# Softmax attention of the second layer from tile 15 down to tile 0, with the first expert's network for one group of four tiles between its passes

**Profile.** One profiled execution on the slowest core, in us unless ns is written; L12 is line 12 of the kernel. 1 busy time (PEld: TensorE's weight loads), 2 busy tenths in 40 slices (PEclk: granted clock), 3 DMA queues, 4 the chain that ended last, 5 costly groups with the idle time before them and its releaser, 6 DMA issues.

```text
span 2303.2 us, 34431 instructions; the slowest of 8 cores (2286.8 to 2303.2 us)
## 1 busy us (share of the span) xinstructions
PE 2076.8 (90%) x11906; PEld 1045.8 (45%) x11906; DVE 1116.7 (48%) x1887; ACT 769.3 (33%) x1146; POOL 325.1 (14%) x729
## 2 busy tenths in 40 slices
PE   5997798999999985699986679999999999999996
PEld 2544354444444432366653444444444444444442
DVE  4465766666666657677755652222222222222255
ACT  3466664433333321455515663111111111111122
POOL 3200433100000034434310110000000000000033
PEclk9999899999999997699998989999999999999998
DMA  9447954522222284400007004222222222221134
GB/s 214 62 136 212 281 177 139 119 73 74 74 74 74 65 92 99 75 38 38 32 16 110 1 2 73 37 38 37 37 37 37 37 37 37 37 43 31 37 112 144
DMA packets 91324, 177.95 MB, mean 77 GB/s; under 512 B 31596, under 2 KB 36756, under 8 KB 91156
## 3 DMA queue, kind: packets, MB, share of 16 engines
q0 software_dynamic: 57200, 66.67, 16.8%
q1 hardware_dynamic: 33956, 109.08, 15.3%
HBM read 199.88 MB, written 25.17 MB: 98 GB/s over the span
## 4 chain that ended last, share of the span: by engine, by line
PE 78%; DVE 6%; issue 5%; DMA 4%; ACT 4%; POOL 2%; DVEq 0%; POOLq 0%; ACTq 0%; SPq 0%
PE ps_m L1033 18%; PE ps_h L665 9%; PE ps_i5a L954 9%; PE ps_i5b L954 9%; PE ps_y L695 9%; PE ps_pj L720 6%; PE ps_o L587 2%; PE ps_s L561 2%; PE ps_om L938 2%; PE ps_qkv L433 2%; PE ps_qkv L481 2%; DMA wv_b<-L_attn_W_qkv 1%; DVE bst L1053 1%; PE ps_w L624 1%; PE ps_qkv L463 1%
## 5 line engine op out<-in xcount | busy, mean ns | idle before, releaser
L1494 DVE SCALAR_TENSOR_TENSOR X<-ps_m,rw_tm,X 128x512 f32<-128x512 f32 x256 | 190.9, 750 | 651.0 <-PE ps_m L1033 651.0
L1033 PE MATMUL ps_m<-w2b,hm 128*128 128x512 bf16 x2048 | 447.6, 379 | 1.9 <-DVE X L1494 1.9
L1033 PEld LDWEIGHTS ps_m<-w2b,hm 128*128 128x128 bf16 x2048 | 200.1, 98 | 244.3 <-issue 3.3
L695 PE MATMUL ps_y<-w2c,hf 128*128 128x512 bf16 x1024 | 232.7, 385 | 25.2 <-DVE X L1276 25.2
L1742 ACT ACTIVATE hm<-ps_i5a 128x1024 bf16<-128x1024 f32 x64 | 65.6, 1025 | 536.0 <-PE ps_i5a L954 536.0
L954 PE MATMUL ps_i5a<-q_fm,w1b 128*128 128x512 bf16 x1024 | 237.6, 386 | 7.6 <-ACT hm L1742 7.6
L665 PE MATMUL ps_h<-q_fm,w1c 128*128 128x512 bf16 x1024 | 238.3, 385 | 1.4 <-ACT w1c L1614 1.4
L954 PE MATMUL ps_i5b<-q_fm,w1b 128*128 128x512 bf16 x1024 | 231.4, 379 | 1.7 <-ACT hm L1742 1.7
L1276 DVE TENSOR_TENSOR X<-X,ps_y 128x512 f32<-128x512 f32 x224 | 152.5, 687 | 127.5 <-PE ps_y L695 127.3
L1636 ACT ACTIVATE hf<-ps_h,b_pp 128x512 bf16<-128x512 f32 x128 | 88.2, 689 | 327.6 <-PE ps_h L665 327.5
L720 PE MATMUL ps_pj<-wqkv,n1b 128*128 128x384 bf16 x1024 | 183.7, 328 | 9.1 <-DVE v_tm L1304 5.8
(11 more groups left out here) (321 smaller groups left out, 2399.7 us busy)
## 6 DMA issues: line engine op xcount, KB each, us to landing
wabs<-L_ffn_W SPq DMA_DIRECT2D x64, 512.0 KB, 5.4
tw<-L_ffn_W SPq DMA_DIRECT2D x64, 512.0 KB, 3.9
w1b<-L_ffn_w POOLq DMA_DIRECT2D x8, 2048.0 KB, 15.4
w2b<-L_ffn_w POOLq DMA_DIRECT2D x8, 2048.0 KB, 15.2
xs<-L_attn_x SPq DMA_DIRECT2D x8, 1024.0 KB, 11.9
xin<-L_attn_x POOLq DMA_DIRECT2D x16, 512.0 KB, 7.1
x_sc<-xin POOLq DMA_DIRECT2D x16, 512.0 KB, 6.3
xr<-x_sc SPq DMA_DIRECT2D x16, 512.0 KB, 4.6
```

The source lines that it names most:

```text
L695: ins = t.matmul(ps_y[k % 3][:], hf[n % 2][:, ic * 512 + u * 128:ic * 512 + (u + 1) * 128], w2c[c % 2][:, ic * 1024 + half * 512:ic * 1024 ...
L1033: ins = t.matmul(ps_m5[k % 4][:], hm[n % 2][:, ic * 512 + u * 128:ic * 512 + (u + 1) * 128], w2b[:, o + ic * 1024 + half * 512:o + ic * 10 ...
L1494: v.scalar_tensor_tensor(dd, ps_m5[k % 4][:], rw2_tm[:, i * 8 + e:i * 8 + e + 1], dd, ALU.mult, ALU.add).then_inc(s_mev, 1)
```

**Starting point.**

| what | value |
|---|---|
| time, median of 3 runs | 2301.88 us (2301.31 to 2302.03) |
| the profiled execution's own time | 2304.73 us |
| span of its slowest core (core 7) | 2303.2 us; cores 2286.8 to 2303.2 |
| TensorE busy over the span | 2076.8 us, 90% |
| VectorE, ScalarE, GpSimd busy | 1116.7, 769.3, 325.1 us |
| TensorE busy at 1225 to 1240, 1240 to 1255, 1255 to 1270 us | 12.90, 11.13, 12.04 of 15 us; clock 0.91, 1.00, 1.00 |
| TensorE busy at 1270 to 1285, 1285 to 1300, 1300 to 1315 us | 8.56, 11.95, 10.86 of 15 us; clock 0.80, 0.98, 1.00 |
| TensorE busy at 1315 to 1330, 1330 to 1345, 1345 to 1360 us | 9.03, 12.06, 11.01 of 15 us; clock 0.78, 1.00, 1.00 |
| TensorE busy at 1405 to 1420 us, the expert network | 13.62 of 15 us; clock 1.00 |
| longest TensorE waits, 1195 to 1420 us | 19.7 us for ScalarE's copy of transposed probabilities, 12.5 us for the gate's logits, 9.5 us for the load of `op_b` |

**Computes.**

```python
q = jnp.einsum('btc,ech,bte->bth', n1, q_proj, rw)          # k, v likewise
scores = jnp.where(causal, jnp.einsum('bth,bsh->bts', q, k) * scale, -jnp.inf)
attn = jnp.einsum('bts,bsh->bth', jax.nn.softmax(scores, axis=-1), v)
attn_out = jnp.einsum('bth,ehc,bte->btc', attn, o_proj, rw)
hs = x + attn_out
n2 = _layernorm(hs, ln2_w, ln2_b)
rw2 = _gating(n2.reshape(b * t, c), moe_sim, moe_gates, MIN_MOE).reshape(b, t, -1)
inter = jax.nn.gelu(jnp.einsum('btc,eci->btei', n2, w1), approximate=False)
moe_out = jnp.einsum('btei,eic,bte->btc', inter, w2, rw2)
return hs + moe_out
```

**Modification.** The tiles run from 15 down to 0 (`i = 15 - j`), in all engines and in the gate. The first four units take the groups in the order 3, 2, 1, 0. Unit 0 (tiles 12 to 15) is done whole inside the attention: iterations 8 to 11 hold one quarter of its inner part each, iterations 12 to 15 two of its eight outer pieces each, one half before the transposes of the probabilities and one half behind the output projection. Its inner results have one PSUM buffer (`ps_i5[1]`, in banks that the narrower scores leave free) and its Gelu stands at the end of ScalarE's iteration. Unit 1's inner part takes the place of unit 0's in iterations 17 to 20; the main loop starts at unit 2.

```diff
-    hm = [at("hm%d" % k, [128, 8 * 512], BF16, WS + 8192 * k) for k in range(2)]
+    hm_buf = [at("hm%d" % k, [128, 8 * 512], BF16, (ABS0, WS, WS + 8192)[k]) for k in range(3)]
...
+    def inner_psum(n, ipr):
+        return ps_i5[1 if n == 0 else ipr % 2]
+    def outer_psum(k):
+        return ps_mf[k % 2] if k < 8 else ps_m5[k % 4]
...
         def moe_inner_part(n, ipr):
             k = 4 * n + ipr
             if k % 16 == 0:
+                t.wait_ge(s_mw1[n // 4 % 2], 16 * (n // 8 + 1))
+            if n == 0:
+                if ipr == 0:
+                    t.wait_ge(s_e7, 4)
+                    t.wait_ge(s_ex, 8)
+                else:
+                    t.wait_ge(s_mg, k)
+            else:
                 t.wait_ge(s_mg, k - 1)
...
+            moe_inner_half(n, ipr, 0)
...
+        def moe_outer_unit(k):
+            n, u, half = k // 8, k % 8 // 2, k % 2
...
+                t.wait_ge(s_mg, 4 * (n + 1))
+            if 2 <= k < 8:
+                t.wait_ge(s_mev, k - 1)
...
         for it in range(NT + 5):
             if it < NT:
-                i = it
+                i = 15 - it
...
+            if 8 <= it < 12:
+                moe_inner_part(0, it - 8)
+            elif 12 <= it < 16:
+                moe_outer_unit(2 * (it - 12))
+            j = it - 1
+            if 0 <= j < NT:
+                pt_block(j, 0)
             if 0 <= it - 3 < NT:
                 o_proj(it - 3, 0)
+            if 0 <= j < NT and ngrp[15 - j] == 2:
+                pt_block(j, 1)
             if 0 <= it - 3 < NT:
                 o_proj(it - 3, 1)
+            if 8 <= it < 12:
+                moe_inner_half(0, it - 8, 1)
+            elif 12 <= it < 16:
+                moe_outer_unit(2 * (it - 12) + 1)
...
             if it > NT:
-                moe_inner_part(0, it - NT - 1)
+                moe_inner_part(1, it - NT - 1)
+                moe_inner_half(1, it - NT - 1, 1)
...
-        for n in range(1, 32):
+        for n in range(2, 32):
...
     VectorE, iterations 12 to 15:
+            if 12 <= it < 16:
+                moe_add(2 * (it - 12))
...
+            if 12 <= it < 16:
+                moe_add(2 * (it - 12) + 1)
...
     ScalarE, end of the iteration, behind the eviction of ps_n2m and the gate's exponential:
+            if 8 <= it < 12:
+                moe_gelu(0, it - 8)
             if it > NT:
-                moe_gelu(0, it - NT - 1)
+                moe_gelu(1, it - NT - 1)
```

More of the change, by code:

```diff
@@ L275, in build @@
     with ExitStack() as z:
-        ps_i5 = [ps(z, "ps_i5%s" % nm, [128, 1024], F32) for nm in "ab"]
+        ps_i5 = [ps(z, "ps_i5a", [128, 1024], F32)]
+        with ExitStack() as y:
+            ps_mf = [ps(y, "ps_mf%d" % k, [128, 512], F32) for k in range(2)]
+        ps_i5.append(ps(z, "ps_i5b", [128, 1024], F32))
         ps_m5 = [ps(z, "ps_m5%d" % k, [128, 512], F32) for k in range(4)]
@@ L383, in gate_no, with moe_group, hm @@
     def gate_no(mi, t0):
-        return t0 // 2 if mi == 0 else 8 + t0 // 4
+        return t0 // 2 if mi == 0 else 8 + (12 - t0) // 4
+    cmoa = [sum(ngrp[15 - x] for x in range(j)) for j in range(NT + 1)]
+    def moe_group(n):
+        return 3 - n if n < 4 else n % 4
+    def hm(n):
+        return hm_buf[n if n < 2 else 2 - n % 2]
+    def inner_psum(n, ipr):
+        return ps_i5[1 if n == 0 else ipr % 2]
+    def outer_psum(k):
+        return ps_mf[k % 2] if k < 8 else ps_m5[k % 4]
     def grid(tl, t0, n):
@@ L915, in n2_tok, with pt_block, o_proj @@
             return lambda cc: act_fm[:, cc * T + i * 128:cc * T + (i + 1) * 128]
-        def pt_block(i, bg):
-            n = cgrp[i] + bg
-            j0, j1 = bg * 8, min(i + 1, bg * 8 + 8)
+        def pt_block(j, bg):
+            i = 15 - j
+            b0, b1 = bg * 8, min(i + 1, bg * 8 + 8)
             if bg == 0:
-                t.wait_ge(s_ex, i + 1)
-                t.wait_ge(s_ate, max(i - 1, 0))
-            else:
-                t.wait_ge(s_pte, n)
-            for j in range(j0, j1):
-                ins = t.transpose(ps_T[:, (j - j0) * 128:(j - j0 + 1) * 128], P2[i % 2][:, j * 128:(j + 1) * 128], idbf[:])
+                t.wait_ge(s_ex, j + 1)
+                t.wait_ge(s_ate, max(j - 1, 0))
+            else:
+                t.wait_ge(s_pte, cmoa[j] + 1)
+            for b in range(b0, b1):
+                ins = t.transpose(ps_T[:, (b - b0) * 128:(b - b0 + 1) * 128], P2[j % 2][:, b * 128:(b + 1) * 128], idbf[:])
             ins.then_inc(s_ptt, 1)
-        def o_proj(i, half):
+        def o_proj(j, half):
             if half == 0:
-                t.wait_ge(s_ate, i + 1)
-                t.wait_ge(s_hs, i)
-                if i == 0:
+                t.wait_ge(s_ate, j + 1)
+                t.wait_ge(s_hs, j)
+                if j == 0:
                     t.wait_ge(s_op, 16)
-            elif i >= 2:
-                t.wait_ge(s_e7, i - 1)
+            elif j >= 2:
+                t.wait_ge(s_e7, j - 1)
             for e in range(8):
-                ins = t.matmul(ps_om[:, half * 512:(half + 1) * 512], afm[i % 2][:, e * 128:(e + 1) * 128],
+                ins = t.matmul(ps_om[:, half * 512:(half + 1) * 512], afm[j % 2][:, e * 128:(e + 1) * 128],
                                op_b[:, e * 1024 + half * 512:e * 1024 + (half + 1) * 512],
@@ L941, in o_proj, with moe_inner_half @@
             ins.then_inc(s_om, 1)
+        def moe_inner_half(n, ipr, half):
+            e, g_ = n // 4, moe_group(n)
+            o = (e % 2) * 8192
+            ic = 2 * ipr + half
+            for cc in range(ND):
+                ins = t.matmul(inner_psum(n, ipr)[:, half * 512:(half + 1) * 512],
+                               w1b[:, o + cc * 1024 + ic * 128:o + cc * 1024 + (ic + 1) * 128],
+                               act_fm[:, cc * T + g_ * 512:cc * T + (g_ + 1) * 512],
+                               start=(cc == 0), stop=(cc == ND - 1))
+            if half == 1:
+                ins.then_inc(s_mi, 1)
         def moe_inner_part(n, ipr):
-            e, g_ = n // 4, n % 4
-            o = (e % 2) * 8192
             k = 4 * n + ipr
             if k % 16 == 0:
-                t.wait_ge(s_mw1[e % 2], 16 * (e // 2 + 1))
-            if k >= 2:
-                t.wait_ge(s_mg, k - 1)
[L951 to L958, removed]
+                t.wait_ge(s_mw1[n // 4 % 2], 16 * (n // 8 + 1))
[6 more added lines that the diff above has]
+            else:
+                t.wait_ge(s_mg, k - 1)
+                if k == 4:
+                    t.wait_ge(s_ex, 16)
+                    t.wait_ge(s_e7, 8)
+                if k == 5:
+                    t.wait_ge(s_mev, 8)
+            moe_inner_half(n, ipr, 0)
         def moe_inner(n):
@@ L962, in moe_inner @@
                 moe_inner_part(n, ipr)
+                moe_inner_half(n, ipr, 1)
+        def moe_outer_unit(k):
+            n, u, half = k // 8, k % 8 // 2, k % 2
+            o = (n // 4 % 2) * 8192
+            if k % 8 == 0:
+                if n % 4 == 0:
+                    t.wait_ge(s_mw2[n // 4 % 2], 16 * (n // 8 + 1))
+                t.wait_ge(s_mg, 4 * (n + 1))
+            if 2 <= k < 8:
+                t.wait_ge(s_mev, k - 1)
+            elif k >= 8:
+                t.wait_ge(s_mev, k - 3)
+            for ic in range(ND):
+                ins = t.matmul(outer_psum(k)[:], hm(n)[:, ic * 512 + u * 128:ic * 512 + (u + 1) * 128],
+                               w2b[:, o + ic * 1024 + half * 512:o + ic * 1024 + (half + 1) * 512],
+                               start=(ic == 0), stop=(ic == ND - 1))
+            ins.then_inc(s_mm, 1)
         t.wait_ge(s_qke, 16)
@@ L998, in tensor_program @@
+            j = it - 5
+            if 0 <= j < NT:
+                t.wait_ge(s_e7, j + 1)
+                t.wait_ge(s_nge, 16 + j)
+                t.wait_ge(s_asc, min(it - 1, NT))
+                gate_matmuls(16 + j, n2_tok(15 - j), 1, ps_ag[:, 128:264])
+            j = it - 2
+            if 0 <= j < NT:
+                t.wait_ge(s_asc, j + 1)
+                t.wait_ge(s_pte, cmoa[min(it, NT)])
                 for e in range(8):
-                    ins = t.transpose(ps_T[:, e * 128:(e + 1) * 128], asc[i % 2][:, e * 128:(e + 1) * 128], idbf[:])
+                    ins = t.transpose(ps_T[:, e * 128:(e + 1) * 128], asc[j % 2][:, e * 128:(e + 1) * 128], idbf[:])
@@ L1010, in tensor_program @@
+            if 0 <= j < NT:
+                t.wait_ge(s_pte, cmoa[j + 1])
+                t.wait_ge(s_asc, j)
+                if j >= 4:
+                    t.wait_ge(s_nge, 16 + j - 3)
+                for b in range(16 - j):
+                    ins = t.matmul(ps_ag[:, 0:128], PT2[:, b * 128:(b + 1) * 128], v_tm[:, b * 128:(b + 1) * 128],
+                                   start=(b == 0), stop=(b == 15 - j))
                 ins.then_inc(s_pv, 1)
-            i = it - 4
-            if 0 <= i < NT:
-                t.wait_ge(s_ap7, i + 1)
+            j = it - 4
@@ L1014, in tensor_program @@
+            if 0 <= j < NT:
```

(137 more changed lines are left out.)

37 lines of the change are left out of this document (4 added, 33 removed).

**Estimate beforehand.** The prediction took the attention as bound by a loop of waits, not by TensorE. Gains of 27.6 and 8 us (36) against costs of 7, 30 and 4 us (41) gave 5 us net slower: 2308 us, range 2290 to 2321.

**After the run.** New time over old: 1.0073, so slower.

The changed kernel is slower: the ratio of its time to that of the kernel before is 1.0073, 95% interval 1.0056 to 1.0090, 2318.6 us against 2301.9 us, some 16.8 us more. (The four executions of the changed kernel have a median of 2405.32 us, because two of them were disturbed on one die; the ratio leaves those out.) The profiled execution took 2318.61 us.

The account below looks back on a forecast made before the run.

Parts of the forecast that it names:

- 27.6 us leave the main loop: Main loop: eight pairs of eight-matmul pieces, 8 × 3.45 = 27.6 us, move into iterations 8 to 15; the gross gain.
- iterations 9 to 12 become about 15.6 us: Attention loop: first piece waits for the previous iteration's Gelu behind the eviction; 7.4 us more each, four times, 30 us.
- the clock, if it fell in the gaps: TensorE in gaps of 5 us: a falling clock would make the kernel a little slower still; no size given.
- running large tiles first gains 8 us: Attention: large tiles fill the 18.34 us load of op_b, and narrow tiles have no second block behind the gate; 8 us gained.
- iteration 8 costs 4 us: Attention, iteration 8: it waits for the eviction itself, 4 us.
- iterations 13 to 15 cost 7 us: Attention: two pieces of 1.73 us in slack of 0.56 and 1.10 us cost about 2.3 us per iteration, 7 us.
- cost 41 us against gain 36 us: Whole kernel: the forecast's costs in the attention against its gains, net 5 us slower.
- The strongest other way: Iterations 9 to 12: Gelu ready before TensorE asks, 2.3 us each, 2286 us; chance 0.27 for any gain over 0.2%.

**Why the prediction was right in direction and too small.**

The main cause of the outcome is the wait for the first unit's Gelu at the front of iterations 9 to 12, where the first of the two pieces put into an iteration stands (a piece is eight matmuls of the expert network). There is one buffer for the unit's inner results, its Gelu stands on ScalarE behind the eviction of the normalized tile (ScalarE's copy of it out of PSUM), and TensorE, which works in order, asks for it before it does the transposes and the projection. These used to run under the eviction; in the changed kernel they run after eviction, table load and Gelu. An iteration takes about 17.2 us (10 to 12) where it took 8.2. With the waiting piece moved behind the projection and nothing else changed in the work, it takes 11.7 us and the kernel 0.9964 of the time before, some 2294 us; with the Gelu taken in halves, so that the piece stays in front but waits for nothing, about 10.2 us and 0.9987, some 2299 us. The changed kernel takes 2318.6 us, the kernel before 2301.9.

Point by point:

- That 27.6 us leave the main loop was right. From the main loop's start to the end of the span it is 893.2 us before and 865.7 us after.
- That iterations 9 to 12 become about 15.6 us: the chain was right (eviction 2.9 us, table load and Gelu 2.3 us, piece, transposes, two halves of the projection, second piece, gate, values) at the full clock. With TensorE kept busy through the gap by transposes that nobody reads, an iteration took 15.65 us. In the changed kernel iterations 10 to 12 took 17.0 to 17.5 us. Against the kernel with the reversal alone, iterations 9 to 12 cost 8.0, 8.4, 9.0 and 8.9 us, together 34.3 us where 30 were forecast.
- That the clock, if it fell in the gaps, would cost a little more: this term was mis-sized. The granted clock was 0.80 in iterations 10 to 12, and the eight matmuls behind each gap took 3.53 to 3.57 us in place of 1.89. Filling the gap made iterations 9 to 12 shorter by 6.1 us in all, so the clock cost about 6 us. The prediction called it a little and gave it no term in its sum. The Trainium skill's page "TensorE: Matmul & The Clock Gate" (Part 1: The HAM clock gate) has the array at 1.2 GHz when idle and 2.4 GHz when busy; the trace agrees, with 3.57 us behind a gap against 1.89, close to two to one.
- That running large tiles first gains 8 us: this step failed. With the reversal alone the attention took 201.5 us, against 202.2 before. The estimate took the load of the output projection's weights as time that the three largest tiles could fill, and had no row for how long these take. They put the first projection at 23.1 us after the first scores, where it was 16.8 with the smallest tiles and the wait for the load. From there to the main loop the reversed order saves 7.0 us (178.4 against 185.4), and the 6.3 us lost in front take nearly all of it back.
- That iteration 8 costs 4 us and iterations 13 to 15 cost 7 us: measured were 5.6 us and 5.5 us, against the kernel with the reversal alone. In iteration 8 TensorE waited 2.8 us for the eviction, and the piece behind that wait took 3.34 us. The 7 us contain a slip: pieces of 1.73 us in idle times of 0.56 and 1.10 us leave 1.17 + 0.63 = 1.8 us for an iteration, not 2.3, so 5.4 us for three. That the measured sum is so close to this is luck, as the three cost 1.0, 3.0 and 1.5 us: in iteration 14, behind the gate, the first piece ran slowly too (3.41 us).
- The sum: cost 41 us against gain 36 us was forecast, 5 us net and a little more, 2308 us. Measured were a cost of 45.0 us (246.5 - 201.5) against a gain of 27.5 + 0.7 us, 16.8 us net. The largest error is the reversal's 8 us, of which 0.7 came; the next is the clock's 6 us. Iteration 8 was 1.6 us dearer than forecast, while iterations 13 to 15, and 9 to 12 without the clock's share, were each between 1 and 2 us cheaper.
- The strongest other way, a Gelu that is ready before TensorE asks, did not occur in this kernel. Where the Gelu was taken in halves, which made it so for most iterations, the kernel came out some 3 us faster than before, not the 16 us that were given for it: the reversal's gain is missing there too, ScalarE with its two table loads was busy for 9.94 of 10 us in iterations 10 and 11, and waits of 2.8, 5.1 and 3.9 us were left in iterations 8, 9 and 12.

The function's table load is 1.28 us each time, and the Gelu starts 0.01 to 0.02 us after it. The Trainium skill's page "ScalarE: Activation LUTs" (What ACT_TABLE_LOAD costs) has about 1.28 us for the load and about 1.38 us more for a drain, 2.66 us for each switch. The load agrees; the drain is not seen here, since the eviction ends at 1328.02, the load runs from 1328.04 to 1329.32 and the Gelu starts at 1329.33.

With the identity in place of the first unit's Gelu, which takes both loads away, the attention became 9.1 us shorter, but the clock still fell in the gap of 3.68 us that was left. With the wait moved behind the projection the pieces still lengthen the attention by 18.6 us (220.1 against 201.5), where the change lengthens it by 45.0. Of the 18.6 us, 15.8 lie in iterations 8 to 12, close to the pieces' own 5 × 3.45 us: at that place TensorE does them in its own time, with nearly none of it hidden. Iterations 13 to 15 cost 3.0 us. The kernel gains by what leaves the main loop, 27.7 us against the kernel with the reversal alone.

**What to carry to other kernels.**

Filling an engine's idle time with other work is free only if the filler waits for nothing at the place where it stands: on an engine that works in order, a wait at the front of an iteration holds back everything behind it. Even without a wait it costs its own time where the engine has little idle time left: the pieces moved behind the projection still cost 15.8 of 17.3 us in five iterations. Before a piece is set into a loop, ask what its result's buffer waits for and when that is done within the loop; put the piece behind the work that can run meanwhile, or split the buffer so that the part it needs is free earlier. And price work moved under a load by its own chain from first instruction to last, not by the length of the load.

**What the runs showed of the hardware that had not been expected.**

Behind a gap of some 5.1 us TensorE ran at little more than half its speed for the next eight matmuls (3.53 to 3.57 us against 1.89) in each of iterations 10 to 12, although the engine was busy for most of the rest of the iteration, 11.3 to 11.5 of 17 us in all; 64 transposes that nobody reads, 3.74 us in the gap, made the kernel about 8 us faster than it was without them. A gap of 3.68 us brought the clock down as well, and the slow stretch behind it reached further: 4.01 and 4.30 us for the sixteen matmuls of the projection in two iterations, where they take 3.45 with a gap of 5.1 us, so that a shorter wait gave back less than its own length. The length of the gap alone does not decide: behind a wait of 2.8 us in iteration 8 the eight matmuls took 3.34 us in the changed kernel and 1.89 us in the one with the identity, in one execution each.
